# A two-layer transformer block on eight cores: its two batches out of step by three experts, the router and attention done batch by batch, scores on 32 rows

## The chip, the cores and the metric

The kernel runs on all 8 cores of one Trainium2 chip. Each core takes 2 of the 16 batches and works alone; no core talks to another. The metric is the device time in microseconds (us) of the slowest core; a profiled execution also gives the span of each core, from its first to its last instruction. The engines of a core are TensorE (PE; PEld is its weight load), VectorE (DVE), ScalarE (ACT), GpSimd (POOL) and SyncE (SP, which here only issues transfers). Each engine runs its own program in order, and they meet at semaphores.

## The reference

The stream x has 16 batches of 128 tokens and 128 features. Two layers are applied, each with attention over a context and a mixture of eight experts:

```
for L in (0, 1):
    # attention: 16 heads of 8 features, keys and values from ctx (16, 128, 128)
    q, k, v = heads(layernorm(x) @ Wq.T + bq), heads(ctx @ Wk.T + bk), heads(ctx @ Wv.T + bv)
    s = (q @ k.T * tau[b] + fside[b, :]) / sqrt(8)
    x = x + merge(softmax(s) @ v) @ Wo.T + bo
    # router: the two best of eight experts, weights that add up to 1
    g = top2_weights(layernorm(x) @ Wg)          # layer 1: softmax(... + bg) first
    # all experts, 128 -> 512 -> 128, weighted by g
    h = act(einsum(layernorm(x), W1) + b1)       # relu in layer 0, exact gelu in layer 1
    x = x + sum_e g[:, e] * (h_e @ W2[e] + b2[e])
```

All inputs and the result are float32.

## The kernel before

**Tiling.** A core holds its two batches as X, 128 tokens on the partitions, two times 128 features (`early_sb`). All eight experts are computed for all tokens, for both batches in one go: `xt2` is the normalised stream turned to features on the partitions, 256 tokens wide. The first product of an expert (`H`) is 4 chunks of hidden units, each a float32 matmul of 256 columns (two instructions); ScalarE applies bias and relu or gelu (L648); the second product (`Y`) makes 4 chunks times 2 batches of 128 columns (L521); VectorE multiplies by the gate and adds to X (`weigh_output`, L805).

**Attention.** Queries and keys are split into a high and a low part in a 32-bit format whose matmuls pass once (float32r). Small selection matrices (`sel_k`, `sel_q`, loaded from memory as `sel_raw`, 256 KB) arrange high parts, low parts, the shift and the maximum as 32 rows for each head, four heads (a unit) on 128 partitions. The keys of a unit are spread into a block-diagonal matrix `k_blocks`, filled with zeros beforehand (GpSimd L305 and VectorE L840), by copies from PSUM for batch 0 of layer 0 and by transfers for the rest (L265, L272). Scores (`A`, L411) are one matmul of 512 columns per unit; VectorE takes the negative maximum over keys (L714); a matmul adds it to the queries as two more rows (`mT`, L418 and L422); ScalarE or VectorE copies the result (`q_max`, L540, L681). Then the scores are made again, transposed and with the maximum taken off (`B`, L433), 16 matmuls of 128 columns with 128 rows per batch; ScalarE takes the exponential (L620); `PV` (L449) multiplies by the values, whose extra column of ones gives the sum. `heads_t` is copied out, transposed back (`pT`, L458), divided (`softmax_end`), transposed (`oT`), multiplied by Wo (`wo`, with a bias row first, L468) and added to X (L737).

**Norms.** `variance` and `normalise` (L697 to L707) run on VectorE; GpSimd raises the variance to the power -1/2 (L296), one batch at a time. The transposes `xT1` and `xT2` turn the normalised stream.

**Router.** Both batches together: logits (`lg`), then about twelve short VectorE operations (L751 to L790) that wait for one another. The exponential of the shifted logits is taken by ScalarE in layer 0 (L653, behind expert 0's activations) and by GpSimd as a power of e in layer 1 (L314), where ScalarE has the gelu table loaded. `gT` turns the gates and `gb` (L493) multiplies them by the output biases.

**Order.** TensorE's order is written by hand in `ATTENTION_ORDER` (L67) and `experts_order`: one string of steps per layer. `F:n` and `W:n` are n filling matmuls on zeros (L329) into a bank of PSUM that is free. Layer 0's string also holds layer 1's keys and values (`next_kp`, `next_ks`, `next_vp`). An expert's first product is issued one expert ahead of its second. Layer 1's attention starts with the norms of both batches, once the last expert of layer 0 has been added to both. The eight banks of PSUM are shared out by hand: four for scores, two for heads, two for small results, and in the expert stage three for `H` and three for `Y`.

**Transfers.** SyncE issues stream, context with two weights, selections, late constants, expert 0, the other attention weights, then waits for keys and zeros, issues four key transfers and experts 1 to 7; layer 1's key transfers and experts wait for the last transposed scores of layer 0. ScalarE's queue has the shifts, the bias row and the output biases.

## Time and profile before

| | |
|---|---|
| median of 3 runs | 132.4 us (132.1 to 133.24) |
| profiled execution | 132.63 us, span 130.8 us on core 3, the slowest (the cores: 127.6 to 130.8) |
| busy, share of the span | PE 94%, PEld 78%, VectorE 42%, ScalarE 43%, GpSimd 10% |
| L509 `H` matmuls | 128 instructions, 33.4 us busy, 411 ns each |
| L521 `Y` matmuls | 256 instructions, 30.8 us busy, 275 ns each |
| L329 filling matmuls | 118 instructions, 21.7 us busy |
| L648 activations | 64, 28.6 us, 476 ns each |
| chain that ended last | PE 84%, VectorE 8%, transfers 2% |
| read from memory | 9.83 MB; largest: 16 expert loads of 512 KB, selections 256 KB |

How to read it: the span is the time from the first to the last instruction of that core, and the time of the execution is 1.8 us longer. TensorE's matmuls overlap in their pipeline, so a matmul's own duration (275 ns) is longer than the step from one to the next (111 ns in the expert stage); steps are read from the chain of waits. A busy TensorE may be doing filling matmuls.

### The profile page before, as it was taken

The page shows a single profiled execution, that of the slowest core. Times are in us where ns is not written, and L with a number is a line of the kernel's source. Part 1 is how long each engine was busy: PE and PEld are TensorE (multiplying, and loading weights), DVE is VectorE, ACT ScalarE, POOL GpSimd, SP SyncE. Part 2 cuts the span into 40 slices and gives each one's busy share as a digit, 9 for nine tenths or more (in the row PEclk, how much of TensorE's full clock was granted, in tenths as well). Part 3 has the DMA queues.
Part 4 walks back from the last instruction along what each step waited for, and adds up shares of the span by engine and source line. Part 5 has one row for each costly group of instructions (what it writes and reads, how often), then busy time and mean ns, then how long its engine had stood idle before and what let it go on. Part 6 is the DMA issues. An engine that isn't in the chain of part 4 may idle for free.

```text
span 130.8 us, 2255 instructions; the slowest of 8 cores (127.6 to 130.8 us)
## 1 busy us (share of the span) xinstructions
PE 122.9 (94%) x866; PEld 102.2 (78%) x866; DVE 55.0 (42%) x168; ACT 56.7 (43%) x131; POOL 13.2 (10%) x20
## 2 busy tenths in 40 slices
PE   6449999999999999999999999999899999999992
PEld 4227868886778889999999766887677988999992
DVE  5797797343605302311114439733724414211112
ACT  3024933764131841555550251667215555444430
POOL 3592000000300000000000300000218000000000
PEclk9999999999555899999999999999995999999999
DMA  3890179993007699940000000000000000000001
GB/s 104 169 293 35 40 137 251 312 351 127 1 0 160 169 225 337 368 188 0 0 0 5 0 0 0 0 5 0 0 0 0 0 5 0 3 0 0 5 0 40
DMA packets 5148, 10.89 MB, mean 83 GB/s; under 512 B 521, under 2 KB 2705, under 8 KB 5138
## 3 DMA queue, kind: packets, MB, share of 16 engines
q1 hardware_dynamic: 4976, 10.54, 28.2%
q10 hardware_dynamic: 162, 0.21, 0.5%
q8 instruction: 7, 0.11, 0.4%
q14 instruction: 3, 0.02, 0.1%
HBM read 9.83 MB, written 0.13 MB: 76 GB/s over the span
## 4 chain that ended last, share of the span: by engine, by line
PE 84%; DVE 8%; DMA 2%; POOL 1%; ACT 1%; issue 1%; DVEq 0%; ACTq 0%
PE bank L509 24%; PE bank L521 22%; PE bank L329 6%; PE bank L433 6%; PE bank L449 3%; DVE xn L707 3%; DMA early_sb<-early 2%; PE bank L411 2%; PE bank L369 2%; PE bank L368 2%; PE bank L458 2%; PE bank L470 2%; PE bank L355 2%; PE bank L377 1%; PE bank L422 1%; PE bank L392 1%
## 5 line engine op out<-in xcount | busy, mean ns | idle before, releaser
L648 ACT ACTIVATE hidden<-bank,late_sb 128x256 f32<-128x256 f32 x64 | 28.6, 476 | 29.3 <-PE bank L509 29.3
L509 PE MATMUL bank<-xt,w_sb 128*128 128x256 f32 x128 | 33.4, 411 | 0.0
L521 PEld LDWEIGHTS bank<-w_sb,hidden 128*128 128x128 f32 x256 | 30.6, 192 | 0.7
L521 PE MATMUL bank<-w_sb,hidden 128*128 128x128 f32 x256 | 30.8, 275 | 0.0
L509 PEld LDWEIGHTS bank<-xt,w_sb 128*128 128x128 f32 x128 | 24.6, 208 | 4.6
L329 PE MATMUL bank<-warm 128*128 128x256 bf16 x118 | 21.7, 321 | 1.1 <-DVE warm L839 1.1
L805 DVE SCALAR_TENSOR_TENSOR early_sb<-bank,gates,early_sb 128x128 f32<-128x128 f32 x32 | 9.8, 347 | 29.1 <-PE bank L521 28.9
L329 PEld LDWEIGHTS bank<-warm 128*128 128x128 bf16 x118 | 13.1, 118 | 4.9 <-DVE warm L839 1.1
L296 POOL TENSOR_TENSOR rstd<-var_eps,minus_half 128x1 f32<-128x1 f32 x8 | 4.4, 560 | 84.3 <-DVE var_eps L703 84.3
L714 DVE TENSOR_REDUCE neg_max<-bank 128x4 f32<-128x512 f32 x16 | 10.1, 684 | 3.2 <-PE bank L411 3.0
L620 ACT ACTIVATE probs<-bank 128x512 f32<-128x512 f32 x16 | 8.7, 600 | 4.3 <-PE bank L433 4.3
L433 PE MATMUL bank<-q_max,k_blocks 128*128 128x128 f32 x64 | 8.8, 280 | 0.1
L433 PEld LDWEIGHTS bank<-q_max,k_blocks 128*128 128x128 f32 x64 | 7.8, 191 | 1.3 <-issue 0.8
L411 PE MATMUL bank<-k_blocks,q_tile 128*128 128x512 f32 x16 | 6.6, 462 | 0.0
L707 DVE TENSOR_SCALAR xn<-early_sb,mv,rstd 128x128 f32<-128x128 f32 x8 | 5.5, 1071 | 1.4 <-POOL rstd L296 1.4
L377 PE MATMUL bank<-early_sb,xn 128*128 128x128 f32 x8 | 2.8, 378 | 2.2 <-DVE xn L707 2.1
L449 PE MATMUL bank<-probs,v_sb 128*32 128x128 f32 x128 | 4.7, 277 | 0.0
L548 ACT ACTIVATE xn<-bank,tau_sc 128x128 f32<-128x128 f32 x4 | 1.4, 368 | 7.5 <-PE bank L377 7.3
L377 PEld LDWEIGHTS bank<-early_sb,xn 128*128 128x128 f32 x8 | 1.3, 166 | 4.0 <-issue 2.4
L582 ACT ACTIVATE q_tile<-bank,late_sb 128x256 fp32r<-128x256 f32 x8 | 3.5, 475 | 1.6 <-PE bank L393 1.5
L877 DVE COPY gates_t<-bank 8x256 f32<-8x256 f32 x2 | 0.8, 412 | 7.1 <-PE bank L484 7.1
L449 PEld LDWEIGHTS bank<-probs,v_sb 128*32 128x32 f32 x128 | 3.1, 109 | 0.6 <-ACT probs L620 0.3
(112 smaller groups left out, 118.5 us busy)
## 6 DMA issues: line engine op xcount, KB each, us to landing
w_sb<-experts SPq DMA_DIRECT2D x16, 512.0 KB, 10.3
k_blocks<-q_max SPq DMA_DIRECT2D x4, 128.0 KB, 2.9
attn_w_sb<-attn_w SPq DMA_DIRECT2D x1, 384.0 KB, 7.9
ctx_w_sb<-ctx_w SPq DMA_DIRECT2D x1, 257.0 KB, 5.5
sel_raw<-sel SPq DMA_DIRECT2D x1, 256.0 KB, 5.9
k_blocks<-q_max SPq DMA_DIRECT2D x4, 64.0 KB, 2.1
early_sb<-early SPq DMA_DIRECT2D x1, 194.0 KB, 3.2
extra_sb<-extra ACTq DMA_DIRECT2D x1, 193.0 KB, 3.4
```

What stands on the lines that cost most here:

```text
L329: pe.matmul(bank[to][:, 0:T], warm[:, 0:P], warm[:, :], start=True, stop=True)
L377: pe.transpose(dst[:, 0:P], xn[:, b, :], ident).then_inc(misc_full, 1)
L411: pe.matmul(unit_bank[j][:, :], q_tile[:, j, tokens(b)], k_blocks[:, b, j, :, :].rearrange("p u t -> p (u t)"), start=True, stop=True).the ...
L433: last = pe.matmul(unit_bank[j][:, u * P:(u + 1) * P], k_blocks[:, b, j, u, :], q_max[:, b, j, :], start=True, stop=True)
L449: last = pe.matmul(pv_bank[b][quadrant(u), j * P:(j + 1) * P], v_sb[:, layer, b, HG * j + u, :], probs[:, b, j, u * P:(u + 1) * P], start= ...
L509: pe.matmul(h_bank[m % H_BANKS][:, 0:T], w_sb[:, layer, e, c * P:(c + 1) * P], xt2[:, :], start=True, stop=True).then_inc(h_full, 1)
L521: last = pe.matmul(y_half(layer, e, b), hidden[:, e % 2, c, tokens(b)], w_sb[:, layer, e, FF + c * P:FF + (c + 1) * P], start=c == 0, stop ...
L620: act.activation(probs[:, b, j, :], unit_bank[j][:, :], ACT.Exp).then_inc(b_free, 1)
L648: act.activation(hidden[:, e % 2, c, :], h_bank[(e * FC + c) % H_BANKS][:, 0:T], func, bias=late_sb[:, C_B1 + m:C_B1 + m + 1]).then_inc(hi ...
L707: dve.tensor_scalar(xn[:, b, :], X[:, b, :], mv[:, b, 0:1], rstd[:, b:b + 1], ALU.subtract, ALU.mult)\
L714: dve.tensor_reduce(neg_max[:, b, j * HG:(j + 1) * HG], unit_bank[j][:, :].rearrange("p (u s) -> p u s", s=P), AX.X, ALU.max, negate=True) ...
L805: dve.scalar_tensor_tensor(out=X[:, b, :], in0=y_half(layer, e, b), scalar=gates[:, b, e:e + 1], in1=X[:, b, :], op0=ALU.mult, op1=ALU.add ...
```

## The change

- **Attention by batch.** Scores, maxima, exponentials, heads, output projection, norm and router of batch 0 come before those of batch 1, and are interleaved with them step by step in TensorE's, VectorE's and ScalarE's programs.
- **Experts in eleven turns.** Turns 0 to 2 are experts 0 to 2 on batch 0 alone (128 columns); turns 3 to 7 are experts 3 to 7 on both batches; turns 8 to 10 are experts 0 to 2 on batch 1. Batch 1's attention ends beside turns 0 to 2, and layer 1's keys, values and batch 0's stream, queries and their selections lie between the turns of layer 0.
- **Scores on 32 rows.** No block-diagonal keys and no zeros for them: each head's 32 rows are a row group of the array, 16 matmuls of 128 columns with 32 rows for scores, and for the transposed ones. The four heads of a row group share a bank. `k_tile` holds the keys of both layers; the key transfers are gone.
- **Selections on the chip.** `sel_k` and `sel_q` are made by VectorE from the identity, which comes with Wq of layer 0 as a transfer of its own; `sel_raw` is gone. Zeros for them and for the maxima are set by VectorE, the values' by GpSimd ahead of the norms; GpSimd also makes the rounded copy of the identity.
- **Biases.** Those of v, o and of layer 1's router are added by VectorE (as columns, or from rows loaded on all partitions) instead of by matmuls of one row.
- **Shifts** are on 3 partitions instead of 128, and their matmul waits for the key part before it by a semaphore (`ks_part`).
- **Transfers.** The context goes to ScalarE's queue; all of layer 0's experts are issued at once, layer 1's at the second norm of batch 0.
- **The exponential of the router** is per batch: in layer 0 behind turn 2's and turn 4's activations on ScalarE, in layer 1 by GpSimd on 8 columns each.

The core of the diff:

```diff
-PE_ORDER = [piece for layer in range(LAYERS) for piece in (*attention_order(layer), *experts_order(layer))]
+LEAD = 3
+TURNS = tuple([(e, (0,)) for e in range(LEAD)] + [(e, (0, 1)) for e in range(LEAD, EXPERTS)] + [(e, (1,)) for e in range(LEAD)])
+FILL = {"W": (4, 0), "U": (5, 0), "V": (7, T)}
+ORDER = (
+    "W:24 kp W:3 xT1:0 W:1 ks xT1:1 W:2 qp:0 W:2 qp:1 qs:00 qs:01 W:2 A:0 vp W:2 qs:10 qs:11 W:7 mT:0 W:3 A:10 B:0 A:11 "
+    "PV:00 A:12 PV:01 V:1 A:13 PV:02 PV:03 mT:1 pT:0 W:2 B:1 W:2 oT:0 W:3 PV:10 wo:0 W:2 PV:11 W:2 PV:12 W:2 PV:13 W:3 "
+    "xT2:0 W:2 pT:1 H:0 lg:0 oT:1 H:1 wo:1 Y:0 H:2 Y:1 xT2:1 H:3 lg:1 gT:0 Y:2 gb:0 H:4 gT:1 Y:3 gb:1 next_kp H:5 Y:4 "
+    "next_ks:0 H:6 Y:5 next_ks:1 next_ks:2 H:7 Y:6 next_ks:3 next_vp H:8 Y:7 H:9 Y:8 next_xT1:0 H:10 next_qp:0 Y:9 "
+    "next_qs:00 next_qs:01 Y:10",
+    "A:0 U:10 xT1:1 U:4 qp:1 U:2 mT:0 U:3 qs:10 qs:11 B:0 U:2 PV:00 A:10 PV:01 V:1 A:11 PV:02 A:12 PV:03 A:13 pT:0 mT:1 "
+    "oT:0 W:3 wo:0 B:1 W:5 PV:10 W:2 PV:11 xT2:0 W:2 PV:12 W:2 PV:13 H:0 lg:0 pT:1 H:1 oT:1 Y:0 wo:1 H:2 Y:1 xT2:1 "
+    "H:3 lg:1 gT:0 Y:2 gb:0 H:4 Y:3 H:5 gT:1 Y:4 gb:1 H:6 Y:5 H:7 Y:6 H:8 Y:7 H:9 Y:8 H:10 Y:9 Y:10")
...
 # SyncE
-            sp.dma_start(sel_raw[:, :, :], sel).then_inc(in_sel, 16)
...
-            for u in range(HG):
-                sp.dma_start(f32(k_blocks[quadrant(u), 1, :, u, :]), f32(k_tile[quadrant(u), 1, :, :])).then_inc(k_blocks_in, 16)
-            for e in range(1, EXPERTS):
+            for e in range(EXPERTS):
                 sp.dma_start(w_sb[:, 0, e, :], experts[e]).then_inc(in_expert[0][e], 16)
+            sp.wait_ge(xn_ready, NB + 1)
...
 # GpSimd
-            pool.memset(f32(sel_q[:, :, :, :]), 0.0).then_inc(sel_zeros, 1)
+            chained(pool.memset(v_sb[:, :, :, :, :], 0.0))
+            pool.memset(v_sb[:, :, :, :, ONE_COL:ONE_COL + 1], 1.0).then_inc(v_const_ready, 1)
             for layer in range(LAYERS):
                 for b in range(NB):
                     inverse_deviation(layer, 0, b)
                 if layer == 0:
-                    pool.memset(f32(k_blocks[:, 1, :, :, :]), 0.0).then_inc(k_zeros[1], 1)
+                    pool.wait_ge(in_ident, 16)
+                    pool.tensor_copy(ident_r[:, :], ident).then_inc(ident_ready, 1)
                 for b in range(NB):
                     inverse_deviation(layer, 1, b)
+                    if layer == 1:
+                        pool.wait_ge(shifted_ready, layer * NB + b + 1)
+                        pool.tensor_tensor(expd[:, b, :], euler[:, :], shifted[:, b, :], ALU.pow).then_inc(exp_ready, 1)
...
 # TensorE, scores of batch 0
+                elif kind == "A" and piece[2] == 0:
...
+                    for j in range(UNITS):
+                        for u in range(HG):
+                            last = pe.matmul(score_bank[u][:, j * P:(j + 1) * P], q_tile[quadrant(u), 0, j, :],
+                                             k_tile[quadrant(u), layer, 0, j, :], start=True, stop=True)
+                            if j == UNITS - 1:
+                                last.then_inc(a_full, 1)
...
 # TensorE, transposed scores
+                    for j in range(UNITS):
+                        for u in range(HG):
+                            last = pe.matmul(score_bank[u][:, j * P:(j + 1) * P], k_tile[quadrant(u), layer, b, j, :],
+                                             q_max[quadrant(u), b, j, :], start=True, stop=True)
...
 # ScalarE, the experts and what lies between them
+                for turn in range(len(TURNS)):
+                    activate(layer, turn)
+                    if layer == 0:
+                        if turn in (2, 4):
+                            router_exponential(turn // 2 - 1)
+                        if turn == 4:
+                            high_keys(1)
+                        if turn == 5:
+                            copy_keys(1, 0)
...
+                        if turn == 9:
+                            temperate(1, 0)
+                        if turn == 10:
+                            high_queries(1, 0)
...
 # VectorE, the main order (each step a helper of the same work as before, for one batch)
+            for layer in range(LAYERS):
+                maximum(layer, 0, 0)
+                if layer == 1:
+                    normalise(1, 0, 1)
+                for u in range(1, HG):
+                    maximum(layer, 0, u)
...
+                columns_of_maxima(layer, 0)
+                if layer == 1:
+                    low_queries(1, 1)
+                    queries(1, 1, 0)
+                queries(layer, 1, 1)
+                add_attention_bias(layer)
+                for u in range(HG):
+                    maximum(layer, 1, u)
+                columns_of_maxima(layer, 1)
+                softmax_end(layer, 0)
+                turned_heads(layer, 0)
+                add_to_stream(layer, "wo", 0)
+                variance(0)
+                normalise(layer, 1, 0)
+                turned_stream(layer, 0)
+
+                dve.wait_ge(pv_full[1], layer + 1)
+                dve.tensor_copy(heads_t[:, 1, :], heads_bank[1][:, :]).then_inc(pv_copied, 1)
+                gates_of = router(layer, 0)
+                next(gates_of)
+                next(gates_of)
+                softmax_end(layer, 1)
+                next(gates_of)
+                turned_heads(layer, 1)
+                next(gates_of)
+                add_to_stream(layer, "wo", 1)
+                variance(1)
+                next(gates_of)
+                normalise(layer, 1, 1)
+                turned_stream(layer, 1)
+                for _ in gates_of:
+                    pass
+                turned_gates(layer, 0)
+                weigh(layer, 0)
+                gates_of = router(layer, 1)
...
+                for turn in range(LEAD, len(TURNS)):
+                    weigh(layer, turn)
```

`router` is a generator: each `next` issues its steps up to the next `yield`; the fourth `next` issues the rank and then waits for the exponential (`exp_ready`).

## Rows read from the trace of the kernel before

**Rows 1.** The page, TensorE clock granted in 40 slices, in tenths.

```profile
PEclk9999999999555899999999999999995999999999
```

**Rows 2.** Windows of core 3: stretch, then busy time (instructions) of each engine, granted clock, DMA.

```profile
0.00:9.60 9.60, 5.24 (x20) 2.99 (x20) 7.51 (x18) 2.18 (x3) 5.95 (x12) 1.00 0.72 186
15.80:40.50 24.70, 24.70 (x192) 19.31 (x190) 11.80 (x32) 10.75 (x26) 1.13 (x2) 0.85 0.59 165
33.30:43.50 10.20, 10.20 (x35) 7.85 (x36) 3.49 (x15) 2.63 (x8) 1.13 (x2) 0.51 0.24 51
40.50:71.30 30.80, 30.80 (x201) 27.89 (x202) 8.08 (x30) 14.25 (x33) 0.00 (x0) 0.95 0.49 149
71.30:77.40 6.10, 5.62 (x46) 4.37 (x44) 2.68 (x11) 2.05 (x6) 1.06 (x2) 1.00 0.00 0
77.40:97.50 20.10, 19.48 (x182) 14.99 (x183) 11.11 (x30) 9.09 (x18) 1.13 (x2) 1.00 0.00 1
97.50:128.50 31.00, 30.94 (x198) 27.86 (x198) 8.70 (x34) 14.31 (x32) 2.91 (x1) 0.94 0.01 1
```

**Rows 3.** Timeline of the first 17 us: start, duration, engine, line, operation, tiles.

```profile
5.92 1.80 POOL L305 MEMSET k_blocks<- 128x2048 f32 x1
6.19 3.41 DVE L707 TENSOR_SCALAR xn<-early_sb,mv,rstd 128x128 f32<-128x128 f32 x2
...
7.66 1.80 POOL L306 MEMSET v_sb<- 128x2048 f32 x1
...
15.79 0.57 PE L411 MATMUL bank<-k_blocks,q_tile 128*128 128x512 f32 x1
```

**Rows 4.** Chain of waits in order of time: start, duration, what.

```profile
12.58 0.21 PE bank L356 x4
...
22.25 1.30 PE bank L433 x12
...
30.40 0.31 PE bank L355
...
30.94 0.59 PE bank L458 x4
...
40.61 4.96 PE bank L509 x16
45.56 1.78 PE bank L521 x16
47.35 1.73 PE bank L509 x8
...
51.08 0.64 PE bank L493 x4
...
97.50 5.24 PE bank L509 x16
```

**Rows 5.** Timeline of layer 1's attention.

```profile
77.89 2.70 DVE L714 TENSOR_REDUCE neg_max<-bank 128x4 f32<-128x512 f32 x4 [1.68 <-PE bank L411]
...
81.78 0.60 ACT L540 ACTIVATE q_max<-bank 128x512 fp32r<-128x512 f32 x1 [2.59 <-PE bank L422]
...
83.13 1.58 ACT L620 ACTIVATE probs<-bank 128x512 f32<-128x512 f32 x3 [0.75 <-PE bank L433]
...
89.89 0.60 ACT L625 ACTIVATE heads_t<-bank 128x512 f32<-128x512 f32 x1 [0.82 <-PE bank L449]
...
93.56 0.29 DVE L737 TENSOR_TENSOR early_sb<-bank,early_sb 128x128 f32<-128x128 f32 x1 [0.48 <-PE bank L470]
...
95.28 0.35 DVE L707 TENSOR_SCALAR xn<-early_sb,mv,rstd 128x128 f32<-128x128 f32 x1 [0.44 <-POOL rstd L296]
```

**Rows 6.** Timeline of layer 1's router.

```profile
98.27 2.91 POOL L314 TENSOR_TENSOR expd<-euler,shifted 128x16 f32<-128x16 f32 x1 [3.02 <-DVE shifted L752]
98.43 0.29 DVE L760 TENSOR_TENSOR cmp_low<-cmp_ge,late_sb 128x128 f32<-128x128 f32 x1
```

**Rows 7.** Groups of instructions: line, operation, shapes, count, busy us, mean ns, idle before.

```profile
L788 DVE TENSOR_SCALAR gate_small<-gate_small 128x2 f32<-128x2 f32 x2 | 0.3, 170 | 0.1
```

968 lines of the change are left out of this document (500 added, 468 removed), and 7 rows, old and new, of the table ATTENTION_ORDER.

## The prediction

> **What bounds the kernel now.** I read the page first. TensorE is busy nearly throughout, but part of that is filling matmuls on zeros, so the busy share says little. The clock line [rows 1] shows full speed but for two stretches. Then the windows, cut where the work changes [rows 2]: 15.8 us until the first score matmul starts; 24.7 us for layer 0's attention and router; 30.8 us for its experts; 6.1 us in which TensorE only fills while the stream is normalised and the new queries are made; 20.1 us for layer 1's attention; 31.0 us for its experts. Last the chain of waits [rows 4]. In both expert stages it is TensorE alone: 1.73 us for one expert's first product, 1.78 us for its second, 3.51 us per expert, 28.1 us for eight. This floor stays. Only the first two products, taken together, are slow: 4.96 and 5.24 us instead of 3.46, at the half clock (1.2 GHz). In layer 0 the half clock reigns from 33.3 to 43.5 [rows 2], after a stretch of short transposes and weight loads.
> In the attention stages the chain hops between VectorE (maxima, 2.70 us a batch), ScalarE (0.60 us to copy the queries, 0.53 us for an exponential) and TensorE [rows 5]. There a batch's latency counts, not work.
>
> **The sum, part by part.** The profiled execution took 132.63 us on a span of 130.8, 0.2% above the median of 132.4; I sum against 132.63.
>
> *1. Start to first score matmul: 15.8 to 12.8, -3.0.* The two normalisations of the start take 3.41 us [rows 3] against 0.35 us later [rows 5]; they run beside two GpSimd memsets of 1.80 us. The first memset (zeros for the block-diagonal keys) goes, the other moves ahead of the statistics. So the first normalisation ends near 6.3 instead of 9.6. From there to the scores the old kernel needs 6.1 us. The new one needs no spread keys, but it has the key matmuls between the two transposes, and they wait for the low half of the shifts on VectorE: I hold 6.4. The context now comes on ScalarE's queue beside the stream, 256 KB of selections are gone, and eight expert loads are issued at once, behind everything that the start needs. The GpSimd copy of the identity lies beside the first normalisation: between 0 and one memset (1.8 us), taken as 0.1, since it is short. Selections made on VectorE: about six operations of 0.2 us, half of them under the wait for the inverse deviation.
>
> *2. Scores on 32 rows.* The old weight-bound matmul of 128 columns takes 0.108 us (12 in 1.30) [rows 4]. The old key matmuls already use 32 rows each: four with 256 columns take 0.21 us, so four row groups ran together. Sixteen such matmuls of 128 columns cost between 0.2 (four at a time) and 1.73 us (one by one); I take 0.65 for scores and the same for their transposed copies. The gain is hidden: the maxima behind them take 2.70 us.
>
> *3. Layer 0, first score to first expert product on both batches: 26.2 instead of 24.7.* Batch 0's chain by [rows 5]: scores to copied queries 5.0 (77.4 to 82.4), 0.75 to the first exponential, 4 x 0.53 = 2.1, the last value product 0.35: the heads are copied at 8.2. From that copy to the addition to the stream it is 3.7, from the addition to the end of the normalisation 2.1, but batch 1's four maxima and its query copy are queued between on VectorE and TensorE (+0.9). With 0.4 for transpose and copy, batch 0 is ready at 15.3. Then batch 1: its heads are copied (0.7) and transposed (0.6), expert 0's product on one batch (0.89) and the logits (0.2) follow in TensorE's order, and VectorE takes two router steps ahead of batch 1's division (1.7 together). Here TensorE has **a first gap of 1.9 us**. VectorE's fourth router step then waits for the exponential, which ScalarE makes only behind the third turn's activations; queued behind that wait on VectorE are batch 1's addition, statistics and normalisation. So from 19.5 on, batch 1's transpose and output product (0.55), three half products (2.7), the activation and the exponential (0.6), 2.1 for addition to normalisation and 0.8 for transpose and copy come one after the other: ready at 26.2, with **a second gap of 1.8 us** behind turn 1's second product. By then 5 half-size products are done (4.45 us). 26.2 - 4.45 = 21.75 against 24.7: **-2.9**.
>
> *4. Layer 0's experts.* The same products: 3 x 1.78 for batch 0, 5 x 3.51, 3 x 1.78 for batch 1 = 28.2. Newly among them: layer 1's keys 0.43, four key units at 0.54 (from 30.40 to 30.94) [rows 4] plus 0.1 for the added wait, 2.6; values 0.7; transpose, query product and two selections of four matmuls 1.2; logits of batch 1 0.25: **+5.2**. The gates' transposes and bias rows (0.64 for the latter) were there before. Third gap: batch 1's transposed gates stand ahead of turn 3's second product; its exponential comes behind turn 4's activations, then six router steps of 0.2 (0.17 and the step between two) [rows 7]: the gates come 2.15 us after TensorE is free. At the end 0.7 and 0.35 us, for layer 1's first stream and queries. Together **+3.2**. A transfer is not late: layer 1's weights are issued at batch 0's second normalisation, 45 us ahead.
>
> *5. The boundary.* Layer 1's first scores follow the last product directly: **-6.05**. Its cost is in part 4 and in the next.
>
> *6. Layer 1, to the first product on both batches: 24.5 - 4.45 = 20.05 against 20.1.* Statistics of batch 1 stand ahead of the first maximum (1.1), its queries ahead of the transposed scores (0.3), and the Gelu table load now lies at the first turn; the exponential no longer waits for activations. Nothing gained: **0**. Behind it logits and a small gap: **+0.4**. The clock loss at each expert start (1.5 and 1.8 us) is kept as it was: 0.
>
> Sum: -3.0 - 2.9 + 5.2 + 3.2 - 6.05 + 0.4 = -3.15, so **129.5 us**. The work's end (last addition, output) is unchanged.
>
> **A rule weighed.** In layer 1 the router's GpSimd power took 2.91 us, and beside it VectorE's product of two on-chip operands took 0.29 us [rows 6]: no delay. The sum goes by that. The Trainium skill, page "SBUF — State Buffer", section "Who interferes with whom", says that a VectorE instruction with two SBUF inputs contends with a GpSimd one that reads SBUF. By this rule batch 1's steps beside batch 0's power would be held up; this trace disagrees. The same section says that the two engines' shared port is an exclusive lock; by that, too, the normalisation beside the memsets waited.
>
> **Rivals.**
> *Gaps that stay shut (0.22), 124.5.* The gaps of parts 3 and 4 make 6.9 us. If VectorE and ScalarE come 2 us earlier at each, most of them go. For it: the gaps are differences of long sums of single latencies, each rounded up. Against it: each rests on a wait that stands in the program's order. 5 of the 7 us gone give 124.5.
> *The half clock lasts longer (0.20), 135.5: the slower side.* The gaps lie around the first products on both batches, and no filling matmul stands there. In the old layer 1 the clock fell after a much milder stretch with fills. Place: from turn 3 in both layers. Price: TensorE-bound work at 1.2 GHz costs half of its time; 6 us more of it in each layer is +6.0. It decides from 6.3 us in all (my 3.15 gone). For it: it fell twice in 131 us already [rows 1, 2]. Against it: work that waits for gates loses nothing, and in both layers it came back while the first products ran.
> *Row groups don't overlap (0.07), 133.8.* Then the change doesn't do what K=32 says: scores and copies 1.73 instead of 0.65, +1.1 twice in each layer. Against it: the key row.
> *The start isn't shorter (0.07), 132.5.* The identity copy blocks the normalisation, or ident and context land late: the 3.0 are gone.
> *GpSimd's power holds up VectorE (0.04), 131.2.* On half the columns it takes about 1.6 us, estimated from 2.91 for 16 columns; if batch 1's steps wait for it once, that is the price. Against it: the product beside the power [rows 6]. The Trainium skill's rule above describes such a case.
> *My forecast (0.40)*, own range 127 to 132.
>
> **Numbers.** A measurement of this kernel tells about 1% from no change: faster means below 131.1, slower above 133.7. Faster: 0.31 of my own case, 0.22 of the shut gaps, 0.01 of the power: 0.54. Same: 0.08 own, 0.05 start, 0.03 power, 0.01 each of clock and row groups: 0.18. Slower: 0.19 clock, 0.06 row groups, 0.02 start, 0.01 own: 0.28. The range takes the shut gaps on one side and the clock on the other, 123.5 to 136.5; outside are both gaps and better scores at once, or a half clock through a whole expert stage.
>
> **What would show it.** First normalisation of 0.35 us and scores at 12.8 (part 1); sixteen scores in under 1 us (2); first product on both batches 26 us behind the scores, with two TensorE gaps of 2 us before it, the second put down to the normalised stream (3); TensorE waiting 2 us for the gates' transpose (4); under 0.5 us between last product and scores of layer 1 (5); 24.5 us to layer 1's fourth turn (6); a clock line with no more fives than now. I am wrong if the sum of gaps is under 3 us, or if more than 16 us run at 1.2 GHz behind the start.

## The result, and the profile after

The changed kernel takes **152.5 us** (median; 151.4 to 152.67) where the one before takes 132.4 (132.1 to 133.24): a ratio of 1.145, 95% interval 1.119 to 1.171. Forecast were 129.5 us with a range up to 136.5. The prediction was wrong, in sign and far outside its range. (In some executions the cores of one or both dies show a lower clock than the others, and the kernel before took 132 us in one call and 145 in another, so totals of different calls compare only roughly, and the stages below say more.)

The page of the changed kernel, slowest core (6); its execution took 152.36 us:

```profile
span 150.6 us, 2476 instructions; the slowest of 8 cores (143.9 to 150.6 us)
PE 133.0 (88%) x941; PEld 105.6 (70%) x941; DVE 57.2 (38%) x206; ACT 55.9 (37%) x138; POOL 10.3 (7%) x19
...
PEclk9975559556999789999999999655569999999998
...
PE 79%; DVE 9%; ACT 5%; issue 3%; POOL 1%; ACTq 0%
```

Against the clock line of before [rows 1] the half clock lasts much longer: slices 4 to 10 but for the seventh (the start and layer 0's attention) and 26 to 30 (94 to 113 us, the middle of layer 1's attention). The mean granted clock of this core is 0.849 against 0.948 before, which, with only 1.2 and 2.4 GHz as levels, makes 45 us at 1.2 GHz against 14. The chain is still TensorE, with less of its time in experts.

I cut each core's trace at the first score matmul of a layer, at the first first-product on both batches (turn 3; expert 0 before), and at the last second product. In us, core 3 of before and core 6 of after:

| stage | before | predicted | after | other cores of after |
|---|---|---|---|---|
| start to first score | 15.8 | 12.8 | 16.3 | 14.3 to 16.7 |
| layer 0, to the product on both batches | 24.7 | 26.2 | 33.8 | 32.6 to 33.9 |
| layer 0, to the last product | 30.8 | 34.75 | 37.1 | 35.5 to 38.7 |
| boundary | 6.1 | 0.05 | -0.1 | -0.1 |
| layer 1, to the product on both batches | 20.0 | 24.5 | 33.1 | 31.9 to 33.2 |
| layer 1, to the last product | 31.1 | 27.0 | 26.5 | 26.5 |

The two attention stages miss by 7.6 and 8.6 us, the start by 3.5, layer 0's experts by 2.4.

**The start.** Timeline of core 6 (start, duration, engine, line, operation, tiles, idle before and what ended it):

```profile
5.52 0.33 DVE L737 TENSOR_SCALAR xn<-early_sb,mv,rstd 128x128 f32<-128x128 f32 x1
...
6.84 1.28 ACT L580 ACT_TABLE_LOAD   x1 [6.84 <-PE bank L354]
...
8.13 0.47 ACT L580 ACTIVATE k_hi<-bank,ctx_sb 128x256 fp32r<-128x256 f32 x1
...
8.64 0.48 DVE L711 SCALAR_TENSOR_TENSOR k_lo<-bank,ctx_sb,k_hi 128x256 fp32r<-128x256 f32 x1 [2.79 <-ACT k_hi L580]
...
10.24 1.19 PE L380 MATMUL bank<-extra_r,unit_r 3*128 3x256 f32 x4 [0.67 <-DVE extra_r L901]
11.36 0.47 PE L394 MATMUL bank<-ident_sb,xn 128*128 128x128 f32 x1
```

The normalisation takes the 0.33 us forecast, against 3.41 for two [rows 3], and ends at 5.85. But ScalarE's table load of 1.28 us has moved: before it stood at 2.12 us with nothing ahead of it; now it comes behind a wait for the key product, VectorE sits idle 2.79 us for it, and TensorE runs at half clock there.

**Layer 1's attention.** The chain of waits on core 6 from 95.5 us (start, duration, what):

```profile
95.50 0.65 PE bank L476 x8
96.15 1.04 PE bank L436 x4
97.19 0.58 PE bank L476 x8
...
98.10 1.04 PE bank L436 x4
99.14 0.58 PE bank L476 x8
99.73 1.04 PE bank L436 x4
100.77 0.58 PE bank L476 x8
101.36 1.04 PE bank L436 x4
102.40 1.04 PE bank L488 x4
```

L476 are batch 0's value products, L436 batch 1's scores, one head group each time. Batch 0's exponentials were done at 96.9, but its last value product ends at 101.3: four score pieces of batch 1 stand between and behind. The windows of the stage (columns as in [rows 2]) give the clock:

```profile
87.00:95.00 8.00, 6.62 (x72) 4.90 (x70) 5.53 (x15) 1.48 (x4) 0.55 (x1) 0.99 0.01 2
95.00:105.00 10.00, 9.50 (x60) 6.56 (x58) 3.68 (x9) 2.73 (x6) 0.00 (x0) 0.50 0.00 0
105.00:113.00 8.00, 7.49 (x66) 3.85 (x66) 1.91 (x7) 3.92 (x7) 0.55 (x1) 0.56 0.01 2
113.00:119.00 6.00, 5.96 (x50) 5.39 (x47) 3.69 (x17) 3.73 (x12) 2.06 (x2) 1.00 0.00 1
```

Some 17 us of the stage run at 1.2 GHz, with TensorE busy nearly throughout. The earliest stretch, still at full clock, was not as full: 6.62 us of 8.

**What was forecast and is there.** TensorE's waits from 39 to 84 us on core 6 (line waited for, us in total, times, longest):

```profile
PE bank L394 <- DVE xn L737: 2.0, 2, 1.7
PE bank L511 <- DVE gates L853: 1.9, 1, 1.9
PE bank L494 <- DVE attn L778: 1.4, 1, 1.4
```

These are the second, third and first gap, forecast as 1.8, 2.15 and 1.9.

### The profile page after: what moved, and what is told of

The parts are those of the page before. It is cut to its first block, busy times and chain, and to the rows that moved or that the text cites. A ratio compares the mean times of both kernels' runs of the same rounds, so it can differ in the third digit from the quotient of the medians.

```text
span 150.6 us, 2476 instructions; the slowest of 8 cores (143.9 to 150.6 us)
## 1 busy us (share of the span) xinstructions
PE 133.0 (88%) x941; PEld 105.6 (70%) x941; DVE 57.2 (38%) x206; ACT 55.9 (37%) x138; POOL 10.3 (7%) x19
## 4 chain that ended last, share of the span: by engine, by line
PE 79%; DVE 9%; ACT 5%; issue 3%; POOL 1%; ACTq 0%
PE bank L535 19%; PE bank L550 17%; PE bank L350 10%; PE bank L476 5%; PE bank L436 4%; PE bank L461 2%; PE bank L408 2%; PE bank L488 2%; PE bank L448 2%; ACT hidden L635 2%; PE bank L380 2%; PE bank L409 2%; POOL rstd L317 1%; PE bank L394 1%; PE bank L499 1%
## 5 line engine op out<-in xcount | busy, mean ns | idle before, releaser
L635 ACT ACTIVATE hidden<-bank,late_sb 128x128 f32<-128x128 f32 (+1 forms) x88 | 32.8, 415 | 34.7 <-PE bank L535 33.9
L535 PE MATMUL bank<-xt,w_sb 128*128 128x128 f32 (+1 forms) x176 | 37.0, 343 | 1.1 <-DVE xt L797 0.9
L535 PEld LDWEIGHTS bank<-xt,w_sb 128*128 128x128 f32 x176 | 27.4, 194 | 6.9 <-ACT hidden L635 2.6
L550 PEld LDWEIGHTS bank<-w_sb,hidden 128*128 128x128 f32 x256 | 30.8, 192 | 0.4
L755 DVE TENSOR_REDUCE neg_max<-bank 128x4 f32<-128x512 f32 x16 | 10.6, 688 | 11.1 <-PE bank L436 9.8
L476 PE MATMUL bank<-probs,v_sb 128*32 128x128 f32 x128 | 8.9, 370 | 0.5 <-ACT probs L624 0.5
L436 PEld LDWEIGHTS bank<-k_tile,q_tile 32*128 32x128 f32 x32 | 6.2, 268 | 2.0 <-issue 2.0
L436 PE MATMUL bank<-k_tile,q_tile 32*128 32x128 f32 x32 | 7.5, 370 | 0.0
L476 PEld LDWEIGHTS bank<-probs,v_sb 128*32 128x32 f32 x128 | 3.2, 130 | 4.4 <-ACT probs L624 2.3
L408 PE MATMUL bank<-q_hi,sel_q 128*128 128x128 f32 x16 | 5.3, 352 | 0.7 <-ACT q_max L619 0.4
L409 PE MATMUL bank<-q_lo,sel_q 128*128 128x128 f32 x16 | 5.2, 345 | 0.0
L408 PEld LDWEIGHTS bank<-q_hi,sel_q 128*128 128x128 f32 x16 | 4.1, 256 | 1.4 <-issue 0.7
L394 PE MATMUL bank<-ident_sb,xn 128*128 128x128 f32 x8 | 2.8, 351 | 2.4 <-DVE xn L737 2.4
```

The lines of the kernel that those rows point to most:

```text
L408: pe.matmul(at, sel_q[:, 0, 2 * half + n, :], q_hi[:, tokens(b)], start=True, stop=False)
L409: last = pe.matmul(at, sel_q[:, 1, 2 * half + n, :], q_lo[:, tokens(b)], start=False, stop=True)
L436: last = pe.matmul(late_score_bank[u % 2][:, j * P:(j + 1) * P], q_tile[quadrant(u), 1, j, :], k_tile[quadrant(u), layer, 1, j, :], start= ...
L476: last = pe.matmul(heads_bank[b][quadrant(j), u * P:(u + 1) * P], v_sb[:, layer, b, HG * j + u, :], probs[:, b, u, j * P:(j + 1) * P], sta ...
L535: pe.matmul(h_bank[m % H_BANKS][:, at], w_sb[:, layer, e, c * P:(c + 1) * P], xt2[:, at], start=True, stop=True).then_inc(h_full, 1)
L550: last = pe.matmul(y_bank[turn % Y_BANKS][:, tokens(b)], hidden[:, turn % 2, c, tokens(b)], w_sb[:, layer, e, FF + c * P:FF + (c + 1) * P] ...
```

## The experiments

There are two theories. **Order:** pieces of the two batches stand in each other's way on TensorE and VectorE, whatever the clock. **Clock:** the attention stages run at 1.2 GHz for want of work, and that is the excess. A third, that matmuls on 32 rows are costly in themselves, was tested on the way. All experiments are edits of the changed kernel unless another base is named.

### Early table

```
+            act.wait_ge(warm_ready, 1)
+            act.activation(table_scratch[:, :], warm[:, 0:1], ACT.Copy)
```
ahead of ScalarE's first wait. 

> The changed kernel with one activation on zeros ahead of ScalarE's first wait, so that the table load (1.28 us, at 6.84 in the changed kernel, behind the wait for the first key product) is done while ScalarE waits anyway. If the load stands on the path to the first score: high keys start at 6.9 instead of 8.1, first score matmul at 15.0 to 15.3 instead of 16.3, whole time 1.0 to 1.3 us lower (about 151). If something else sets the start (shifts, queries): under 0.4 us.

First score at 12.7 to 13.0 us on most cores (14.6 on some) instead of 14.3 to 16.7; total 151.5 (two runs, 149.7 and 153.2). Timeline of ScalarE, core 6:

```profile
2.53 1.28 ACT L643 ACT_TABLE_LOAD   x1 [2.53 <-issue]
3.83 0.20 ACT L643 ACTIVATE table_scratch<-warm 128x1 f32<-128x1 bf16 x1
5.86 0.47 ACT L580 ACTIVATE k_hi<-bank,ctx_sb 128x256 fp32r<-128x256 f32 x1 [1.83 <-PE bank L354]
```

`k_hi` comes 2.27 us earlier and the scores 2 to 3.5 us, more than was expected of a load of 1.28: the start loses less to the half clock too (granted clock 1.00 up to the first score on cores 1, 4 and 7; it was 0.79 on core 6 of after). Layer 1 stays at 33.1 (32.0 on one core). On the cores with the early score, part 1's sum was right but for this load.

Layer 0's attention moved as well, and not alike on all cores. Windows of that stage on core 1 and on core 6, same kernel, same execution (columns as in [rows 2], the granted clock is 0.98 and 0.82):

```profile
12.94:40.42 27.48, 22.50 (x240) 16.90 (x240) 13.33 (x42) 10.66 (x26) 1.10 (x2) 0.98 0.71 260
12.77:44.73 31.96, 27.16 (x240) 20.45 (x240) 13.42 (x42) 10.62 (x26) 1.10 (x2) 0.82 0.55 183
```

So with the order of the change untouched, layer 0 takes 27.5 us where the clock holds (core 4 too), 1.3 over the forecast, and 32.0 where some 12 us run at 1.2 GHz. On cores 1 and 4 the half clock then fell on the experts instead, which took 38.3 and 40.0.

The Trainium skill, page "ScalarE: Activation LUTs", section "What ACT_TABLE_LOAD costs", gives 1283 ns for the load and some 1380 ns for a drain, 2.66 us in all, for every switch to another set. The trace has the first number; of the second nothing is seen: in after, `k_hi` starts 0.01 us behind the load, and at layer 1's switch (load from 110.42 us on core 6) ScalarE stands still for 0.01 us ahead of the load and as long behind it.

### Scores in pairs

Batch 1's units 0 and 1, then 2 and 3, alternate between two row groups. 

> The changed kernel with batch 1's scores made two row groups at a time (matmuls of groups 0 and 1 alternate, then 2 and 3) instead of one group after the other. Theory order (four matmuls in one row group can't overlap, 1.04 us a group at the half clock, and they stand ahead of batch 0's chain): two groups take little more than one did, so about 2 us less per layer of TensorE time between the first exponentials and the heads' transposes, whole time 3 to 4 us lower (149). Theory clock (the half clock is what costs): the matmuls still run at half speed, pairs take 1.0 to 1.2 us, but later waits eat most of it; 1 to 2 us lower (151).

147.3 us; layer 0 33 to 30.4 (30.2 to 32.1), layer 1 33.1 to 30.3 on six cores. Eight matmuls in pairs take little more than four alone (0.70 us against 0.59 at full clock, below), and there are two pieces in the way instead of four. But the clock rose as well: those six cores were granted 0.83 over layer 1's stage, against 0.74 in after. Core 3 still had 0.74 and took 32.3, core 4 had 0.70 and took 33.9. Without the clock, then, the pairs gave at most 0.8 us in layer 1.

### More fill, layer 1 only

```
-    "A:0 U:10 xT1:1 U:4 qp:1 U:2 mT:0 U:3 qs:10 ... B:0 U:2 PV:00 ... oT:0 W:3 wo:0 B:1 W:5 PV:10 W:2 ...
+    "A:0 U:15 xT1:1 U:6 qp:1 U:7 mT:0 U:7 qs:10 ... B:0 U:6 PV:00 ... oT:0 W:4 wo:0 B:1 W:6 PV:10 W:3 ...
```


> The changed kernel with more filling matmuls in layer 1's attention only (U:15, 6, 7, 7, 6 in place of 10, 4, 2, 3, 2 ahead of the waits between 87 and 95 us), layer 0 as it is. Theory clock: the clock doesn't fall at 94.9, the groups of scores take 0.59 instead of 1.04 us, value products 0.36 instead of 0.58, and the stretch from layer 1's first score to its first product on both batches falls from 33.1 to 27 to 28 us; whole time about 147. Theory order: the clock holds, but the stretch falls by 2 us or less (151). If the fills don't hold the clock: the same or 1 us more, and neither is told.

151.0 us; layer 1 33.1 to 29.8, layer 0 (unchanged, a control) 32.6 to 35.7. Twenty-four more fills, useless work, shorten the stage by 3.3 us (29.6 to 29.9 on all cores), and its granted clock rises from 0.74 to 0.89. That is for the clock.

### The kernel before without its attention fills

The base is the kernel before; all F and W of layer 1's attention string but the first 22 are out. 

> The kernel before without the filling matmuls inside layer 1's attention (the 22 at its start stay). Theory clock: the clock falls to 1.2 GHz there as in the changed kernel, and the stretch from first score (77.4) to first expert product (97.5) grows from 20.1 to 25 or more; whole time 138 or more. Theory order: the clock matters little in a stage bound by latency; the stretch is 19.5 to 22 us, whole time 132 to 134.

146.6 us against 145.5 for the kernel before in that call. Layer 1's attention takes 20.4 to 22.3 us instead of 20.0. The clock did fall, as the theory of the clock had it: over this stage it was 1.00 before [rows 2] and is 0.73 on core 7 and 0.82 on core 6. Fill does hold the clock up in the old kernel too. But 12 us at 1.2 GHz cost core 7 only 2.3 us of this stage, where 17 cost the new one 5.6 to 5.9 (below). The experts behind it take 31.8 and 32.3 us on these two cores instead of 29.4 to 31.1. So the old attention, in which both batches' pieces follow one another, is much less open to the clock than the new one.

### The changed kernel again

> The changed kernel once more, as it is, on the chip of the next three, to compare on one chip. Every theory: the same stretches as before, first score at 14 to 16.7, 33 us from layer 1's first score to its first product on both batches, 26.5 us from there to the last product.

151.8 us, 1.141 of the kernel before (1.131 to 1.150), the same stages.

### Table, pairs and fill together

> The changed kernel with the early table load, the paired scores and more filling matmuls in both layers together. In single runs layer 1's stretch fell from 33.1 to 30.3 with pairs and to 29.8 with fills. If clock and row groups are two separate causes: 27 to 28 us with both. If they are one (pairs only shorten what the half clock stretched): 29 to 30. First score at 12.8 to 13.5. Whole time 140 to 143 by the first, 144 to 146 by the second.

142.05 us. Start 12.3 to 13.7, layer 0 27.9 (from 33), its experts 35.5 on three cores and 38.7 to 40.1 on the others (half clock at the first product), layer 1 28.6 to 30.8. Layer 0's attention now keeps its clock on all cores (1.00 on core 6). The table alone gave 27.5 at full clock, so pairs and fill save nothing there but the clock. Ten of the twenty us are back, but in layer 1 pairs and fill together give no more than either alone: I had expected them to add up there.

### The second pair behind the last value product

```
-PV:00 A:10 PV:01 V:1 A:11 PV:02 A:12 PV:03 A:13 pT:0 mT:1
+PV:00 PV:01 V:1 PV:02 PV:03 A:12 A:13 pT:0 mT:1             (layer 0; in layer 1 A:10 A:11 behind PV:00)
-"oT": (6, 6)
+"oT": (7, 6)
```
on top of the last. 

> As the last, and batch 0's chain is freed from batch 1's pieces on TensorE: the second pair of batch 1's scores stands behind batch 0's value products instead of between them, and batch 0's transposed heads use the other small bank, so that they need not wait until ScalarE has copied batch 1's queries. Theory order: batch 0's heads are copied 1.5 to 2 us earlier and its transpose 1 us, layer 1's stretch 2 to 3 us under that of the kernel with the three edits, whole time 4 us lower than that. Rival: VectorE's maxima of batch 1 come later and push the whole back; no gain within 1 us.

144.95 us (142.65 to 148.3; the last kernel 141.9 to 142.2), worse in sum: layer 1 fell from 29.7 to 26.5, layer 0 rose from 27.9 to 32.6. In layer 0 batch 1's second pair has its operands early. Holding it back delays its maxima: their columns, ready for TensorE, start at 10.6 us behind the scores instead of 9.1. And the clock fell there, to 0.84 over the first 13 us behind the scores; how much of the 4.7 us is the one and how much the other isn't told apart. In layer 1 the move is right, though part of its 3.2 us is clock too, since the half-clock slices of that stage are gone on seven cores. One order for both layers was my mistake in that expectation.

### Zeros behind the norms

The base is the kernel before; GpSimd's zeros wait for both normalisations. 

> The kernel before with one edit: GpSimd sets the zeros of the block-diagonal keys and of the values behind the first two normalisations instead of beside them. If the shared port is what held the normalisation (3.35 us for one of 0.35): it ends at 6.6 instead of 9.6; the selections and the context (7.6, 8.1) then set the pace, and the first score comes at 13.5 to 14.5 instead of 15.8: whole time 1.3 to 2.3 us lower than before, so faster than both kernels. If the start hangs on the transfers alone: first score at 15.3 or later, no gain.

132.47 us in the fastest of five executions, against 132.64 in the fastest of seven of the kernel before in that call; first score at 15.5 to 16.8, no gain, although both normalisations together now take 0.6 us instead of 3.41 and end at 6.4 on the earliest core. ScalarE waits 4.1 to 5.3 us for the selections that are loaded from memory. So the memsets did hold the normalisations, but the shorter normalisation alone, the term that part 1 began with, buys nothing. That the change's early scores come from the selections made on the chip and the early context follows from these waits; no run changes them alone.

### The gaps closed

Layer 0's order as in the three together, layer 1's as in the one after, and

```
+                softmax_end(layer, 1)
                 gates_of = router(layer, 0)
                 next(gates_of)
                 next(gates_of)
-                softmax_end(layer, 1)
+                turned_heads(layer, 1)
                 next(gates_of)
-                turned_heads(layer, 1)
...
-                        if turn in (2, 4):
+                        if turn in (1, 3):
```


> The kernel with the early table, batch 1's scores in pairs of row groups and the fuller fill (142.05 us, first score to first product on both batches 27.9 us in layer 0 and about 29.7 in layer 1), with layer 1 in the order in which the second pair stands behind the last value product and oT:0 has its own bank (26.5 us there), layer 0 left in its old order, and two moves aimed at the gaps of the prediction: batch 1's softmax_end ahead of the first router's steps, and each router exponential one turn earlier. Theory (the miss is made of pieces that stand in each other's way between first score and first product on both batches, and of the gaps as predicted): layer 0 25.5 to 27.5 us to that product, the expert stage of layer 0 behind it at or under 35.5 us since the third gap (1.9 to 2.3 us, gates' transpose) shrinks by 1 to 2 us, layer 1 26.5 us, total 135 to 138. Rival (the clock alone decides, the order nothing): stage lengths follow the granted clock and the third gap stays, total 141 to 143. Rival (early softmax_end delays the router's steps, lg's gates come later): first two gaps shrink and the third grows by as much, total 139 to 141.

133.17 us (ten runs) against 132.96 for the kernel before on the same chip: ratio 0.999 (0.990 to 1.008), no difference. The clock line of cores 0 and 2, the first and the second of these two:

```profile
PEclk9999999999999999999999999999999999999999
```
```profile
PEclk9999999999999999999999999995999999999999
```

Stages: 12.4 to 13.8, 24.9, 34.2, -0.1, 27.1 (28.5 on the cores with the one slice), 26.5. TensorE's waits of core 6 from 36 to 72 us:

```profile
PE bank L515 <- DVE gates L859: 0.6, 1, 0.6
PE bank L539 <- DVE xt L803: 0.4, 1, 0.4
PE bank L394 <- DVE xn L743: 0.3, 1, 0.3
```

The first, second and third gap are down to 0.6 us or under, and total and layer 0 came out better than expected. Layer 0's attention, at full clock in the kernel of the three edits as well, fell from 27.9 to 24.9, about what the first two gaps had held (1.4 and 1.7 us); the rest of the gain is clock and layer 1's order.

### Batch 1's scores on all 128 rows

```
-matmul(late_score_bank[u % 2][...], q_tile[quadrant(u), 1, j, :], k_tile[quadrant(u), layer, 1, j, :] ...
+matmul(late_score_bank[u % 2][...], q_tile[:, 1, j, :], k_tile[:, layer, 1, j, :] ...
```


> The changed kernel with batch 1's scores on all 128 rows in place of one row group of 32 (so they are sums over four heads, not the heads' scores); same count, same columns, same waits, same places in the order; batch 0's sixteen stay on row groups. Theory A (a matmul on one row group that follows another on the same group is not overlapped, 0.59 us for four at full clock and 1.04 at half; four on all rows stream one behind the other): four take 0.21 to 0.25 us at full clock and 0.45 at half, the attention stages shorten by about 1.4 us at full clock and up to 2.4 at half from this alone, 33.1 to about 31 us in layer 1, total 148 to 150. Theory B (narrow matmuls let the clock fall too): the granted clock of the stretches with batch 1's scores rises as well and the stages shorten by 4 us or more each, total 142 to 146. Rival (the 0.59 us are the wait for the row groups' operands or banks, not the row group): four still take 0.5 us or more and nothing moves, 151 to 153.

152.4 us (148.9 to 152.7, six runs): the sum moved by little, and the reason is in none of the three expectations as a whole. Pieces of the chain of waits at full clock: four wide ones on core 0 of this kernel, four narrow ones on core 6 of the changed kernel, and eight narrow ones in pairs on core 2 of the kernel with the gaps closed:

```profile
92.03 0.59 PE bank L436 x4
```
```profile
23.66 0.59 PE bank L436 x4
```
```profile
82.86 0.70 PE bank L439 x8
```

A matmul of 128 columns costs the same on 32 rows as on 128: in both traces they start 0.11 us apart, and the 0.59 us of four hold the length of the last one as well. In pairs, two start some 0.003 us apart and the next two 0.11 us later. K=32 saves time only where other row groups run beside it, as in batch 0's sixteen at once. The Trainium skill, page "TensorE: Matmul & The Clock Gate", section "The mechanism", says that a weight load overlaps with running matmuls only where its row group differs; these starts agree. So narrow matmuls as such are not slow.

Whether they help to let the clock fall is another matter, and here the run speaks for it. Layer 0's attention took 29.8 to 31.1 us on all eight cores (from 32.6 to 33.9), at a granted clock of 0.83 on core 6 and 0.88 on core 0, against 0.75 on core 6 of after; the experts behind it gave part of that back (37.1 to 40.3, from 35.5 to 38.7). In six executions 19 of 48 core spans were under 142 us, in the eight of the changed kernel none of 64 (the shortest 142.6). The calls and their chips differ, and seven of the eight cores of the traced execution still lost the clock in layer 1, so this isn't shown to be a cause; it isn't ruled out either.

By luck the run also held a comparison within one execution. One core kept its clock through layer 1's attention. Clock lines of cores 0 and 6, same kernel, same execution:

```profile
PEclk9995556999999879999999999999999999999999
```
```profile
PEclk9975558999868796599999999755559999999999
```

Core 0 took 27.3 us from the first score of layer 1 to the product on both batches, the others 32.9 to 33.2. The matmuls cost the same on either number of rows, so this holds for the changed kernel, whose stage takes 33.1: **the half clock costs 5.6 to 5.9 us of that stage, and 27.3 - 24.5 = 2.8 us are order and size.**

### The two moves alone

> The changed kernel with two moves alone, nothing of the table, the pairs, the fill or the banks: batch 1's softmax_end ahead of the first router's steps, and ScalarE's router exponentials one turn earlier. Both aim at the three TensorE gaps that the prediction named (1.9, 1.8 and 2.15 us in layer 0). Theory A (these gaps are real, but the miss is elsewhere: pieces in each other's way ahead of them, and the half clock): layer 0 from 33 to 31 us to the first product on both batches, its experts from about 36.5 to 34.5, layer 1 33.1 to 32.5 at most, total 147 to 149.5. Theory B (the gaps are what lets the clock fall, so that closing them gives the clock back too): the half-clock slices thin out and the total comes under 143. Rival (they do nothing without the other changes, as the half clock covers them): 151 to 153.

144.8 us (ten runs; the kernel before 145.3 on that chip, the changed one 152.5 and 151.8 on two others). Layer 0's experts take 34.2 on all cores, from 35.5 to 38.7: the third gap is shorter and the half clock at the first product is gone. Layer 0's attention takes 29.7 to 31.4, and 26.0 on core 0, which lost only two slices; layer 1 stays at 31.1 to 33.9. On core 3 layer 0's attention took 31.0 at a granted clock of 0.72, against 33.8 at 0.75 in after: these 2.8 us are order alone, with no help from the clock. The result lies between the expectations of theory A and B.

### Batch 1's addition ahead of the exponential's wait

On top of the kernel with the gaps closed, VectorE's `add_to_stream(layer, "wo", 1)` and `variance(1)` come one router step earlier. 

> The last version (133.17 us, ratio 0.999 to the kernel before; first score to first product on both batches 24.9 us in layer 0 and 27.1 to 28.5 in layer 1) with one more reordering on VectorE: batch 1's addition to the stream and its statistics come ahead of the router step that waits for batch 0's exponential. In layer 1 that addition stood behind the GpSimd power (1.66 us, ended 97.67, addition at 97.78 though its product was there about a microsecond earlier). Theory (batch 1's chain behind batch 0's exponential was the last queueing on the path): the stage from first score to first product on both batches 0.5 to 1.2 us shorter in both layers, total 131.0 to 132.5, ratio 0.985 to 0.997. Rival (the fills and half products that TensorE has in front take the same time): nothing moves, 132.5 to 133.5. Rival (the gates of batch 0 come later and hold up the transposed gates): a gain of 1 us comes back as a gap ahead of turn 3's second product, 133.

132.29 us, with layer 1 at 28.0, and 26.5 on cores that kept the clock (from 28.5 and 27.1); layer 0 24.9 as before. 

> The best version again, unchanged, for its ratio to the kernel before on another chip (132.29 us before, beside a kernel before of 145 us there, which took 132.4 to 133 us on other chips). If the new design with its order mended beats the kernel before in general: 131 to 132.5 us and a ratio of 0.985 to 0.997. If it only stands up better where the kernel before loses its clock: a ratio of 0.998 to 1.005 where that one keeps it.

132.26 us, on another chip. On both the kernel before took 145.3, ratios 0.911 (0.898 to 0.925) and 0.904 (0.894 to 0.913). No call came up in which that one takes 132, so whether this version is faster than the kernel before at its best stays open. These ratios show that it keeps its clock where the other loses it. By its stages it is a little shorter than the kernel with the gaps closed, whose ratio was 0.999 where the kernel before took 133.

### The moves with the fill

> The changed kernel with the two moves (batch 1's softmax_end ahead of the router's steps, exponentials one turn earlier: 144.8 us with the moves alone, attention stages 29.7 to 31.4 and 31.1 to 33.9 us, most of it at 1.2 GHz) and the fuller fill in both layers' attention; table load, pairs and banks as in the change. Theory (the half clock in the attention stages is the larger part of the miss, and it comes from too little filled TensorE time there): the half-clock slices thin out on most cores, stages 26 to 28.5 us in both layers, total 136 to 140. Rival (the fill delays the pieces behind it by as much as the clock gives): clock up, stages unchanged at 30 or more, total 143 to 146. Rival (the clock falls for another reason, the 32-row scores or the short transposes): clock and time unchanged, 144 to 146.

142.8 us (four runs; three at 142.8 to 142.9, and one at 139.8 in which no core took over 138.0). In the traced one, of 142.9, layer 1 took 30.2 to 31.5 (from 31.1 to 33.9) and layer 0 28.2 to 32.7. The theory's 26 to 28.5 was too low, the rival's "unchanged" too high: in layer 1 fill takes 1 to 2 us off and leaves the clock at 0.89 on core 2, and in layer 0 it helped some cores only. With early table, pairs and layer 1's order besides (the kernel with the gaps closed) the half clock goes but for one slice on some cores. None of the edits tried carries the clock through both attention stages alone.

## Why the prediction was wrong

Two steps failed above all. The first is the clock: "The clock loss at each expert start (1.5 and 1.8 us) is kept as it was: 0", with no row for the attention stages of an order that had never run. Instead the changed kernel ran 17 us of each attention stage at 1.2 GHz (granted clock 0.75 and 0.74 on core 6), which cost 5.6 to 5.9 us in layer 1 and, by cores 1 and 6 of the kernel with the early table, 4.5 us for 12 us of half clock in layer 0. The prediction's own sign of being wrong, more than 16 us at 1.2 GHz behind the start, came true: some 39 us on core 6. The second is the order: "Nothing gained: 0" for layer 1, where 2.8 us came at full clock, and 26.2 for layer 0, where 27.5 came. The start and the work of the experts add the rest, part by part:

*Part 1, the start (-3.0 forecast, +0.5 came).* The failing step is "from there to the scores, 6.4": it took over the old chain without asking what else had been hidden in it. The table load was not in the sum, since the old kernel's stood at 2.12 us under the transfers. In the traces of before, of after and of the early table alike, the load stands directly ahead of ScalarE's first instruction, whichever that is. With the load moved the stage is 12.7 to 14.6, and 12.4 to 13.8 in the kernel with the gaps closed.

*Part 2 (0.65 for sixteen scores).* 0.67 us for the sixteen at 87.22 in the trace of after, 1.1 at half clock (16.31): right. But it priced batch 0's form and used it for batch 1, whose scores go one row group at a time: four times 0.59 us, 2.4 instead of 0.65, and 4.2 at half clock.

*Part 3 (layer 0, 26.2).* Both gaps were where they were said to be, the first 0.5 us shorter. Where the changed order kept its clock, with nothing but the table moved, the stage took 27.5; with table, pairs and fill 27.8 to 28.0. So the latencies were off by 1.3 us, and the other 5 to 6.4 us of the 32.6 to 33.9 are clock. Closing the gaps then gave 24.9.

*Part 4 (experts of layer 0, 34.75).* 35.5 on three cores, where the stage ran at full clock, 37.1 on four and 38.7 on one. The near agreement of the three hides an error: a clock loss of 1.5 us is in the forecast, whereas these cores had none, and the kernel with the gaps closed took 34.2 with none and a gap of 0.6. The work was under-priced, as the chain of that kernel on core 0 shows:

```profile
51.37 0.31 PE bank L367
51.68 0.13 PE bank L373
...
51.85 0.38 PE bank L380
52.23 1.92 PE bank L539 x8
```
```profile
138.81 0.67 PE bank L535 x6
...
139.49 0.49 PE bank L535 x2
```

A key unit is 0.86 us, not 0.54 (four: +0.9 with the 0.1 that I had added). A first product behind such a piece is 1.92, not 1.73. And a first product on one batch (the second fence, core 6 of the changed kernel) is 1.17, not 0.89. Its matmuls start 0.11 us apart, as forecast, but the seventh starts 0.29 us behind the sixth, at 139.49: the fourth chunk reuses the first of three banks and so waits until ScalarE has worked off the first chunk (line 635, from 139.07 to 139.44). That wait was in no row of before, where the chunks are twice as long.

*Part 5 (-6.05).* Right: -0.1 us between last product and first score.

*Part 6 (layer 1, 24.5).* Wrong by 8.6. Milestones of batch 0 in us behind the first score, on core 0 of the wide-score kernel, which kept its clock, and on core 6 of after:

| milestone | clock kept | after |
|---|---|---|
| queries copied | 5.8 | 5.8 |
| first exponential starts | 7.6 | 7.6 |
| heads' copy starts | 11.6 | 14.2 |
| addition to the stream starts | 16.2 | 20.1 |
| product on both batches | 27.3 | 33.1 |

From the copied queries to the first exponential the forecast had 0.75 and 0.3 us; it took 1.8, since batch 1's eight selection matmuls go ahead of the transposed scores. From there to the last value product it had 2.1 and 0.35; it took 4.0 at full clock, since batch 1's scores stand between batch 0's value products. These two make 2.3 of the 2.8 us that were missing at full clock; the rest lies further behind and wasn't split. The half clock adds 5.8. What the prediction called "Nothing gained: 0" was never laid out matmul by matmul on TensorE's queue, only on batch 0's own latencies.

*The rival "half clock lasts longer".* It had the right mechanism and half of its price: 6 us more at 1.2 GHz in each layer, 3 us of loss each, +6.0 in all, where layer 1's attention alone lost 5.6 to 5.9. It also had the wrong place: I looked from turn 3 on, behind the gaps, and there layer 1 was at full clock (26.5 us, forecast 27.0). The clock fell earlier, and in layer 1 it fell in the attention stage that the windows of before showed at full clock [rows 2]. The range, cut at 136.5 on this rival's account, was too narrow for the same reason.

*The port rule of the Trainium skill.* The product beside the power (`cmp_diff` beside the 8-column power of 1.65 us) took 0.26 us, as alone. The trace goes on disagreeing with that part of the rule. The part on the exclusive lock fits: two normalisations took 3.41 us beside the memsets and 0.6 without them.

**What let the clock fall** is told apart only in part. Shown: fill brings it back in some slices (layer 1's clock from 0.74 to 0.89), and taking fill out of the kernel before lets it fall there (1.00 to 0.73 on one core); with the early table it holds through layer 0's attention on two cores; closing the gaps keeps it in the experts behind them (the two moves); and it differs between cores that run the same program at once. All edits together keep it nearly throughout. That 32-row scores have a part in it is neither shown nor ruled out, and which least set of edits would do is open.

## What to carry to other kernels

Lay a reordering out on the queue of the engine that is the bound, piece by piece, with the other batch's pieces in their places; a chain of one batch's latencies gives a stage that no queue can deliver, and it missed 2.8 us of layer 1 here at full clock. When two batches go out of step, the engine that was filled by two batches side by side has holes: price the stage at both clock levels from the start, and see whether any stretch between a wait and the next product is thinly filled. And when the first instruction of ScalarE changes, see where its table load goes.

## What the hardware showed

- Matmuls of 128 columns with weights of their own start 0.11 us apart at full clock, on one row group of 32 and on 128 rows alike (four take 0.59 us to the end of the last), and eight alternating between two row groups take 0.70.
- The program alone doesn't settle the granted clock: 27.3 against 32.9 to 33.2 us for one stage of one kernel in one execution, and 27.5 against 32.0 for another.
- GpSimd's power costs 0.55 us on one column, 1.65 on eight and 2.91 on sixteen [rows 6].
- In different calls the kernel before took medians of 132.4, 133.0, 135.4, 145.3, 145.3 and 145.5 us, while the last version took 132.3 in the two with 145.3. The 145.5 and the 135.4 come from one chip.
